# Where nine tap values per output pixel are added: on GpSimd ahead of a product, or inside TensorE by a second product

## The chip, the cores and the metric

The kernel runs on the 8 cores of one Trainium2 chip. Each core works on its own: the weights and the channels are turned so that each core owns 32 of the 256 output channels of the second convolution, and all cores do the first convolution in full. A core has TensorE (matrix products, PE in the rows), VectorE (DVE), ScalarE (ACT), GpSimd (POOL) and SyncE (SP, which only issues transfers here). The metric is the device time of the slowest core, in microseconds (us). The kernel before takes 446.45 us, the median of 3 runs (446.16 to 447.34).

## The reference

An input of 32 images, 256 channels, 28x28 pixels goes through two rounds of the same block. Cut to what matters:

```python
a1 = binary_activation(x, alpha_a1, beta_a1)       # sign(x - beta), scaled and shifted
out = batchnorm(conv3x3(a1, binarize_weight(w1)), g1, b1)
x1 = maxout(out + x, pos1, neg1)
a2 = binary_activation(x1, alpha_a2, beta_a2)
out = batchnorm(conv3x3(a2, binarize_weight(w2)), g2, b2)
return maxout(out + x1, pos2, neg2)
```

`batchnorm` takes mean and variance over all images and pixels of a channel. `binarize_weight` gives sign(w - mean) times a deviation plus the mean, and `binary_activation` a sign plus `beta`. So a convolution falls into three parts: a convolution of signs with signs, the weights' mean times a 3x3 sum of the signs over all channels (the *box sum*), and a value of each tap of the 3x3 kernel, which counts at a pixel only where that tap falls inside the image (the *tap values*; they differ at the border).

## The kernel before, in words

**First phase (up to about 268 us).** For each image ScalarE makes signs, TensorE does the products of the first convolution, ScalarE and VectorE split what comes out, and sums for the first batch norm are gathered. Images are taken in eight groups of four, the *quads*.

**Second phase (about 268 to 421 us), where the change is.** The loop `for m in range(IMAGES + 3 * QUAD)` is written out once in each engine's own queue, and semaphores tie the queues. For image m:

- TensorE (`finish_spread`, L466, with `finish_input`, L515) writes the box-sum and tap-value part of the first convolution to two banks, and adds the input for the upper 128 channels. VectorE (`normalize`, L943) adds the scaled first convolution to it, once for the lower half of the channels (o = 0) and once for the upper (o = 1).
- GpSimd (`add_input`, L1170) adds the input for the lower half. It waits for the semaphore `fin_used` of that image's first `normalize`, and for the input's load.
- ScalarE (`signs2`, L704 and L706) makes two sign patterns of the result, and VectorE (`larger_sign`, L956) takes the larger of the two, three images behind `normalize`. L956 reads two fp16 tiles from SBUF and writes one.

Beside this, the second convolution runs a quad at a time. Its loop position is `g, step = (m - 6) // 4, (m - 6) % 4`. TensorE sums the channels (`channel_sums`, L452), VectorE copies these sums to the tile `vert` (L977), and GpSimd makes the box sums in `box_sums(QUADS + g, part)`: part 0 at step 1 only waits; part 1 at step 2 adds two neighbouring columns to `hor` (L1158) and the third column to the tile `masks`, into `right_sums` (L1159); part 2 at step 3 adds `hor` and `right_sums` into `box` (L1162). Between part 1 and part 2 GpSimd's queue holds the `add_input` of the image of step 3. The last quad's box sum is made by VectorE (`last_box_sums`, L983 to L985). The first phase has the same function with k below 8, where all the parts run at once.

`masks` holds, in rows that the box sums leave at zero, for each tap a picture of 14x28 ones and zeros: one where the tap is inside the image. Adding `masks` to the box sums puts those pictures into the rows of `box`. TensorE then multiplies `box` with `place2`, which holds the weights' means in the box rows and the tap values in the picture rows (`spread2`, L554), once for each half of the rows of an image (r = 0 reads partitions 0 to 63, r = 1 partitions 64 to 127), on top of the sign products of `products2` (L543), which are already in the bank. VectorE copies the sum out (`copy_z2`, L971) and takes statistics (L994).

**The end.** After the last quad's `spread2` the statistics are brought together, TensorE sums them over partitions (L621), a chain of small VectorE instructions gives scale and bias, and the outputs are made and stored (421 to 444 us).

Of the kernel before, what the change touches and what calls it, by code (L numbers as in the profile page):

```python
# [16 lines left out]
IMAGES, CHANNELS, SIDE = 32, 256, 28  # L17
# [6 lines left out]
TILE = ROWS * SIDE  # L24
QUAD = 128 // OWN
QUADS = IMAGES // QUAD
# [47 lines left out]
def binary_resnet_block(nc, x, w1, w2, params, ident16, rows16, const32, out):  # L74
# [5 lines left out]
    with ctx:  # L80
        def sb(name, shape, dt):
            return ctx.enter_context(nc.sbuf_tensor(name, shape, dt))

        def sem(name):
            return ctx.enter_context(nc.semaphore(name))
# [10 lines left out]
        box = sb("box", [128, QUADS, TILE], fp16)  # L96
        place = sb("place", [128, QUAD, HALVES, 128], bf16)
        place2 = sb("place2", [128, 128], bf16)
        D2 = sb("D2", [128, 128], bf16)
        sums = sb("sums", [128, SUMS], fp16)  # L100
        vert = sb("vert", [128, BAND + 4], fp16)
        hor = sb("hor", [128, ROWS, SIDE], fp16)
        masks = sb("masks", [128, ROWS, SIDE], fp16)
# [66 lines left out]
        def z2(g):  # L170
            return conv[:, QUAD * g, :, :].rearrange("p o f -> p (o f)").bitcast(fp32)

        def x1(g):
            return conv[:, QUAD * g + 1, :, :].rearrange("p o f -> p (o f)").bitcast(fp32)

        def spare(g, k):
            return conv[:, QUAD * g + 2 + k, :, :].rearrange("p o f -> p (o f)").bitcast(fp32)
# [5 lines left out]
        def band(flat, start):  # L183

            return flat[:, start:start + BAND].rearrange("p (r c) -> p r c", c=PAD_COLS)[:, :, 0:SIDE]
# [15 lines left out]
        right_sums = sums[:, 0:TILE].rearrange("p (r c) -> p r c", c=SIDE)  # L201

        def z2_bank(g, r):

            k = 2 * g + r
            if k == 2 * QUADS - 1:
                return prod[:, 1, 0, :]
            return prod[:, 2, k % 3, :] if k % 3 < 2 else term[:, 1, :]

        rc = "p (r c) -> p r c"  # L210
# [3 lines left out]
        def final_banks(g):  # L214

            return prod[:, {5: 2, 6: 0, 7: 1}[g], :, :]

        def box_row(j):

            return 32 * (j // PAIR) + BOX_ROWS * (j % PAIR)  # L220
# [55 lines left out]
        pool_step = sem("pool_step")  # L276
        row_step = sem("row_step")
        box_ready = sem("box_ready")
# [94 lines left out]
        def _(pe):  # L373
# [176 lines left out]
            def spread2(g, halves=(0, 1)):  # L550
                pe.wait_ge(box_ready, QUADS + g + 1)
                for r in halves:
                    part = slice(64 * r, 64 * r + 64)
                    last = nc.tensor.matmul(z2_bank(g, r)[:, 0:TILE], place2[part, :], box[part, g, :], start=False,  # L554
                                            stop=True, skip_group_check=True)
                last.then_inc(z2_done if 1 in halves else first_done, 1)
# [32 lines left out]
            for m in range(IMAGES + 3 * QUAD):  # L589

                g, step = (m - START) // QUAD, (m - START) % QUAD
# [31 lines left out]
            for g in ON_PE:  # L623
                pe.wait_ge(z2_copied, QUADS if g == QUADS - 1 else g + 1)
                pe.wait_ge(x1_ready, g + 1)
                for r in range(2):
                    to, part = final_banks(g)[:, r, 0:TILE], slice(TILE * r, TILE * r + TILE)
                    nc.tensor.matmul(to, diagonal, z2(g)[:, part], start=True, stop=False)
                    last = nc.tensor.matmul(to, ident32, x1(g)[:, part], start=False, stop=True)
# [169 lines left out]
        def _(dve):  # L799
            ts, tt, stt = nc.vector.tensor_scalar, nc.vector.tensor_tensor, nc.vector.scalar_tensor_tensor  # L800
# [3 lines left out]
            def link(ins):  # L804

                steps[0] += 1
                ins.then_inc(small_step, 1)
                dve.wait_ge(small_step, steps[0])
# [170 lines left out]
            def last_box_sums():  # L979

                left = COL0 - 1
                dve.wait_ge(chan_copied, 2 * QUADS)
                tt(hor[:, :, :], band(vert, left), band(vert, left + 1), ALU.add)  # L983
                link(tt(right_sums, band(vert, left + 2), masks[:, :, :], ALU.add))
                tt(box[:, QUADS - 1, :].rearrange(rc, c=SIDE), hor[:, :, :], right_sums, ALU.add).then_inc(box_ready, 1)  # L985

            def statistics2(g):
                if g < QUADS - 1:
# [85 lines left out]
            for m in range(IMAGES + 3 * QUAD):  # L1074
                g, step = (m - START) // QUAD, (m - START) % QUAD
# [26 lines left out]
            for k in range(QUADS + AHEAD):  # L1102
                if k < len(ON_VECTOR):
                    g = ON_VECTOR[k]
# [3 lines left out]
                if k >= AHEAD:  # L1108
                    g = k - AHEAD
# [5 lines left out]
        @block.gpsimd  # L1115
        def _(pool):
            tt, copy = nc.gpsimd.tensor_tensor, nc.gpsimd.tensor_copy
            steps = [0]

            def link(ins):  # L1120

                steps[0] += 1
                ins.then_inc(row_step, 1)
                pool.wait_ge(row_step, steps[0])


            def rows2():

                pool.wait_ge(values2_ready, 1)
                pool.wait_ge(rows_ready, 1)  # L1130
                split_parts(boxval2, tapval2.rearrange("p (o t) -> p o t", o=1), 1, copy, tt, link)
                boxes = boxpart[:, 0, :, :].rearrange("p h a -> p (h a)")
                for r in range(2):
                    for j in range(QUAD):
                        at = 64 * r + box_row(j)

                        link(copy(D2[OWN * j:OWN * j + OWN, at:at + BOX_ROWS], boxes[OWN * j:OWN * j + OWN, :]))
                for at, lo, hi in mask_rows:
                    last = copy(D2[:, at:at + hi - lo], tappart[:, 0, :, :].rearrange("p a t -> p (a t)")[:, lo:hi])
                last.then_inc(rows_ready, 1)  # L1140

            def box_sums(k, part=None):

                g, step, left = k % QUADS, 3 * k if k < QUADS else 2 * QUADS + k - 2, COL0 - 1
                if part in (None, 0):
                    pool.wait_ge(chan_copied, k + 1)
                if k >= QUADS and part == 0:

                    pool.wait_ge(fin_term, 2 * QUAD * (k - QUADS + 1))
                if k < QUADS:  # L1150
                    tt(vert[:, 0:BAND], sums[:, 0:BAND], sums[:, PAD_COLS:PAD_COLS + BAND], ALU.add).then_inc(pool_step, 1)  # L1151
                    pool.wait_ge(pool_step, step + 1)
                    tt(vert[:, 0:BAND], vert[:, 0:BAND], sums[:, 2 * PAD_COLS:2 * PAD_COLS + BAND],
                       ALU.add).then_inc(pool_step, 1)
                    pool.wait_ge(pool_step, step + 2)
                if part in (None, 1):

                    tt(hor[:, :, :], band(vert, left), band(vert, left + 1), ALU.add)  # L1158
                    tt(right_sums, band(vert, left + 2), masks[:, :, :], ALU.add).then_inc(pool_step, 1)  # L1159
                    pool.wait_ge(pool_step, step + 3)  # L1160
                if part in (None, 2):
                    tt(box[:, g, :].rearrange(rc, c=SIDE), hor[:, :, :], right_sums, ALU.add).then_inc(box_ready, 1)  # L1162

                    pool.wait_ge(box_ready, k + 1)

            def add_input(m):
                slot = m % V_SLOTS
                pool.wait_ge(half_loaded[0][m % X_SLOTS], 16 * (m // X_SLOTS + 1))
                pool.wait_ge(fin_used, 2 * m + 1)
                tt(late[:, slot, 0, :], late[:, slot, 0, :], xs[:, m % X_SLOTS, 0, :], ALU.add).then_inc(x_added, 1)  # L1170

            for s in range(Q_SLOTS):
                nc.gpsimd.memset(q[:, s, :].bitcast(fp32), 0.0).then_inc(zeroed, 1)
            nc.gpsimd.memset(vert[:, :].bitcast(fp32), 0.0).then_inc(zeroed, 1)
            pool.wait_ge(zeroed, Q_SLOTS + 1)
            pool.wait_ge(masks_loaded, 16)
            for g in range(QUADS):
                box_sums(g)
                if g == 1:
                    rows2()  # L1180

            pool.wait_ge(group_done, GROUPS * IMAGES)
            nc.gpsimd.memset(D_flat[1], 0.0).then_inc(cleared, 1)
            for m in range(IMAGES + 3 * QUAD):
                g, step = (m - START) // QUAD, (m - START) % QUAD
                if m < IMAGES:
                    add_input(m)
                if step and 0 <= g < QUADS - 1:
                    box_sums(QUADS + g, step - 1)
            pool.wait_ge(final_ready, 1)  # L1190
            for g in LINE_BY_POOL:
                pool.wait_ge(normal_ready, ON_VECTOR.index(g) + 1)
                nc.gpsimd.tensor_scalar(spare(g, 0), z2(g), lin2, linbias2, ALU.mult, ALU.add).then_inc(line_ready, 1)  # L1193
# [72 lines left out]
```

## Time and profile before

| | |
|---|---|
| median of 3 runs | 446.45 us |
| profiled execution, its own time | 446.06 us |
| its span, slowest core (core 2) | 444.3 us |
| spans of the eight cores | 440.4 to 444.3 us |
| busy: PE / DVE / ACT / POOL | 377.3 / 400.1 / 341.9 / 145.3 us |

The profiled execution's own time holds 1.8 us more than the span of its slowest core. Busy times are sums over stages in which different engines set the pace, so the second phase is read by itself in the rows below. A row of the timeline has the start of an instruction, its duration, the engine, the line, and output and inputs; where an engine stood idle ahead of it, the row says how long, and for whom. A duration of a TensorE instruction is from its start to the end of its last column, so that rows of neighbouring instructions overlap, and the time that one takes up in a queue of them is the distance of the starts.

### The profile page before, as it was taken

The numbers are of one execution on the slowest core, as the hardware profiler recorded it, in microseconds if no ns is written. First come the engines' busy times: TensorE is split into PE (matmuls) and PEld (weight loads), VectorE is DVE, ScalarE is ACT, GpSimd is POOL, SyncE is SP. The second block draws the span as 40 slices with busy tenths as digits, with TensorE's granted clock in tenths as the row PEclk, the third lists the DMA queues.
The fourth block names the chain that finished last, engine by engine and source line by source line (L and its number), as shares of the span: only waits on it lengthen the run. The fifth ranks groups of instructions, "written<-read, shape, count | busy, mean of one in ns | idle before, by whom it ended". The sixth has DMA issues, their size and how long they took to land. (4 is left out here: it accounts for less than half of the span.)

```text
span 444.3 us, 8401 instructions; the slowest of 8 cores (440.4 to 444.3 us)
## 1 busy us (share of the span) xinstructions
PE 377.3 (85%) x3281; PEld 188.4 (42%) x3281; DVE 400.1 (90%) x630; ACT 341.9 (77%) x430; POOL 145.3 (33%) x137
## 2 busy tenths in 40 slices
PE   0199699999999999999999834889998899888963
PEld 0155355545555455555555412234444344344531
DVE  4579998989989899898998987599999999999786
ACT  1988778788888888888875655889889789789155
POOL 7001204431040310403104004437566475576022
PEclk9999899999999999999999955589999999999968
DMA  7977242424324243242060002776867768651006
GB/s 206 337 206 253 72 147 74 145 75 145 114 104 147 74 145 123 95 146 72 2 215 4 0 1 81 244 214 192 250 180 221 212 179 238 215 151 29 3 37 253
DMA packets 18279, 62.22 MB, mean 140 GB/s; under 512 B 2624, under 2 KB 3008, under 8 KB 18112
## 3 DMA queue, kind: packets, MB, share of 16 engines
q1 hardware_dynamic: 17664, 61.45, 43.5%
q8 instruction: 26, 0.43, 0.4%
q10 hardware_dynamic: 576, 0.24, 0.2%
q14 instruction: 13, 0.11, 0.1%
HBM read 55.26 MB, written 3.21 MB: 132 GB/s over the span
## 5 line engine op out<-in xcount | busy, mean ns | idle before, releaser
L500 PE MATMUL prod<-q,w1t 128*128 128x392 f16 (+3 forms) x1152 | 205.1, 332 | 0.9 <-ACT w1t L726 0.6
L500 PEld LDWEIGHTS prod<-q,w1t 128*128 128x128 f16 x1152 | 107.7, 98 | 85.3 <-issue 14.6
L1170 POOL TENSOR_TENSOR late<-late,xs 128x784 f32<-128x784 f32 x32 | 61.3, 1914 | 71.9 <-DVE late L943 71.4
L704 ACT ACTIVATE q<-late,small 128x784 f16<-128x784 f32 x64 | 66.2, 1035 | 18.8 <-DVE q L956 10.6
L674 ACT ACTIVATE late<-prod 128x784 int16<-128x784 f32 x64 | 52.7, 823 | 28.1 <-PE prod L500 28.0
L943 DVE SCALAR_TENSOR_TENSOR late<-conv,small,prod 128x784 f32<-128x784 int16 x64 | 64.9, 1020 | 8.2 <-PE prod L466 8.1
L906 DVE TENSOR_TENSOR conv<-conv,late 128x1568 int16<-128x1568 int16 x64 | 66.7, 1041 | 0.1
L913 DVE SCALAR_TENSOR_TENSOR late<-conv,term 128x784 f32<-128x784 int16 x60 | 57.9, 965 | 9.5 <-PE term L466 7.9
L706 ACT ACTIVATE w1t<-late,small 128x784 f16<-128x784 f32 x64 | 65.8, 1028 | 0.0
L1151 POOL TENSOR_TENSOR vert<-sums 128x420 f16<-128x420 f16 x8 | 7.3, 910 | 178.2 <-ACT sums L686 178.2
L898 DVE SCALAR_TENSOR_TENSOR late<-late,prod 128x784 int16<-128x784 int16 x64 | 61.8, 965 | 3.9 <-ACT late L674 3.9
L679 ACT ACTIVATE late<-late 128x784 f32<-128x784 f32 x64 | 54.4, 850 | 3.4 <-DVE late L913 3.4
L642 ACT ACTIVATE q<-xs,small 128x1568 f16<-128x1568 f32 x32 | 54.0, 1686 | 0.4 <-DMA xs<-x 0.4
L515 PE MATMUL prod<-xs,c 128*128 128x392 f32 x96 | 43.7, 584 | 11.0 <-DVE late L943 10.9
L956 DVE TENSOR_TENSOR q<-q,w1t 128x1568 f16<-128x1568 f16 x32 | 40.1, 1253 | 0.7 <-ACT w1t L706 0.7
L543 PE MATMUL prod<-q,w2t 128*32 128x378 f16 (+3 forms) x792 | 37.7, 327 | 2.2 <-DVE conv L971 2.2
L674 ACT ACTIVATE conv<-prod 128x784 int16<-128x784 f32 x32 | 26.4, 824 | 16.1 <-PE prod L500 16.1
L898 DVE SCALAR_TENSOR_TENSOR conv<-conv,prod 128x784 int16<-128x784 int16 x32 | 30.9, 966 | 0.5 <-ACT conv L674 0.4
L515 PEld LDWEIGHTS prod<-xs,c 128*128 128x128 f32 x96 | 18.6, 215 | 28.4 <-DVE late L943 19.9
L466 PE MATMUL prod<-box,place 64*128 64x392 f16 x136 | 24.1, 365 | 7.5 <-DVE late L943 6.0
L543 PEld LDWEIGHTS prod<-q,w2t 128*32 128x32 f16 x792 | 19.1, 96 | 15.1 <-issue 3.9
L466 PE MATMUL term<-box,place 64*128 64x392 f16 x120 | 20.7, 341 | 3.5 <-DVE late L913 3.5
(164 smaller groups left out, 356.1 us busy)
## 6 DMA issues: line engine op xcount, KB each, us to landing
xs<-x SPq DMA_DIRECT2D x32, 784.0 KB, 4.4
xs<-x SPq DMA_DIRECT2D x64, 392.0 KB, 4.4
conv<-late SPq DMA_DIRECT2D x32, 98.0 KB, 4.2
out<-conv SPq DMA_DIRECT2D x8, 392.0 KB, 2.6
conv<-w SPq DMA_DIRECT2D x6, 384.0 KB, 8.9
conv<-w SPq DMA_DIRECT2D x1, 1152.0 KB, 17.3
c<-const ACTq DMA_DIRECT2D x1, 128.0 KB, 10.8
masks<-rows SPq DMA_DIRECT2D x1, 98.0 KB, 16.6
```

The source lines that it names most:

```text
L500: last = nc.tensor.matmul(prod[:, i, r, 0:TILE].rearrange(rc, c=SIDE)[:, part[0], part[1]], w1c[:, GROUP_CHUNKS * i + c, :], window(n, h, ...
L515: nc.tensor.matmul(prod[:, 1, r, 0:TILE], ident32, xs[:, m % X_SLOTS, 1, TILE * r:TILE * r + TILE], start=True, stop=False)
L543: last = nc.tensor.matmul(z2_bank(g, r)[OWN * j:OWN * j + OWN, 0:TILE].rearrange(rc, c=SIDE)[:, part[0], part[1]], w2t[:, h, tap, :], wind ...
L674: nc.scalar.activation(to.rearrange("p (r c) -> p r c", r=2), prod[:, i, :, 0:TILE], ACT.Copy, scale=1.0 / PACK).then_inc(upper_ready, 1)
L679: nc.scalar.activation(z[:, o, :], z[:, o, :], ACT.Square, accum_out=zsq[:, o, n:n + 1]).then_inc(squared, 1)
L704: nc.scalar.activation(inner(m)[:, o, :, :], late[:, slot, o, :].rearrange(rc, c=SIDE), ACT.Sign, bias=bias_sign[:, o:o + 1], scale=scale_ ...
L706: last = nc.scalar.activation(other_sign[:, m % 2, o * PIX:(o + 1) * PIX], late[:, slot, o, :], ACT.Sign, bias=bias_sign[:, o:o + 1], scal ...
L898: stt(to.rearrange("p (r c) -> p r c", r=2), up.rearrange("p (r c) -> p r c", r=2), -PACK, prod[:, i, :, 0:TILE], ALU.mult, ALU.add).then_ ...
L906: tt(whole, whole, hl[:, n % 2, i - 1, :, :].rearrange("p o f -> p (o f)"), ALU.add).then_inc(ready, 1)
L913: stt(z[:, o, :].rearrange("p (r c) -> p r c", r=2), conv[:, n, o, :].rearrange("p (r c) -> p r c", r=2), 1.0, bank[:, :, 0:TILE], ALU.mul ...
L943: stt(late[:, slot, o, :].rearrange("p (r c) -> p r c", r=2), conv[:, m, o, :].rearrange("p (r c) -> p r c", r=2), scale[:, o:o + 1], prod ...
L1170: tt(late[:, slot, 0, :], late[:, slot, 0, :], xs[:, m % X_SLOTS, 0, :], ALU.add).then_inc(x_added, 1)
```

## The change

The box sums of the second phase are made without `masks`: the third column is added to `hor` directly. `spread2` multiplies the tile `masks` itself with `place2` and adds that to the bank, ahead of the product with `box`, for each half. The first phase is left as it was.

```diff
@@ spread2 (TensorE)
                 for r in halves:
                     part = slice(64 * r, 64 * r + 64)
+                    flat = masks[part, :, :].rearrange("p r c -> p (r c)")
+                    nc.tensor.matmul(z2_bank(g, r)[:, 0:TILE], place2[part, :], flat, start=False, stop=False,
+                                     skip_group_check=True)
                     last = nc.tensor.matmul(z2_bank(g, r)[:, 0:TILE], place2[part, :], box[part, g, :], start=False,
                                             stop=True, skip_group_check=True)
                 last.then_inc(z2_done if 1 in halves else first_done, 1)
@@ last_box_sums (VectorE)
-                tt(hor[:, :, :], band(vert, left), band(vert, left + 1), ALU.add)
-                link(tt(right_sums, band(vert, left + 2), masks[:, :, :], ALU.add))
-                tt(box[:, QUADS - 1, :].rearrange(rc, c=SIDE), hor[:, :, :], right_sums, ALU.add).then_inc(box_ready, 1)
+                link(tt(hor[:, :, :], band(vert, left), band(vert, left + 1), ALU.add))
+                tt(box[:, QUADS - 1, :].rearrange(rc, c=SIDE), hor[:, :, :], band(vert, left + 2),
+                   ALU.add).then_inc(box_ready, 1)
@@ box_sums (GpSimd)
-                    tt(hor[:, :, :], band(vert, left), band(vert, left + 1), ALU.add)
-                    tt(right_sums, band(vert, left + 2), masks[:, :, :], ALU.add).then_inc(pool_step, 1)
+                    last = tt(hor[:, :, :], band(vert, left), band(vert, left + 1), ALU.add)
+                    if k < QUADS:
+                        last = tt(right_sums, band(vert, left + 2), masks[:, :, :], ALU.add)
+                    last.then_inc(pool_step, 1)
                     pool.wait_ge(pool_step, step + 3)
                 if part in (None, 2):
-                    tt(box[:, g, :].rearrange(rc, c=SIDE), hor[:, :, :], right_sums, ALU.add).then_inc(box_ready, 1)
+                    right = right_sums if k < QUADS else band(vert, left + 2)
+                    tt(box[:, g, :].rearrange(rc, c=SIDE), hor[:, :, :], right, ALU.add).then_inc(box_ready, 1)
```

GpSimd's queue in the second phase, one quad before the change (line, operation, output and inputs, shape, count in a row; `late<-late,xs` is `add_input`):

```order
L1170 TENSOR_TENSOR late<-late,xs 128x784 x3
L1158 TENSOR_TENSOR hor<-vert 128x392
L1159 TENSOR_TENSOR sums<-vert,masks 128x392
L1170 TENSOR_TENSOR late<-late,xs 128x784
L1162 TENSOR_TENSOR box<-hor,sums 128x392
L1170 TENSOR_TENSOR late<-late,xs 128x784 x3
```

The same quad of GpSimd's queue in the changed kernel, whose lines are numbered a little higher:

```order
L1176 TENSOR_TENSOR late<-late,xs 128x784 x3
L1161 TENSOR_TENSOR hor<-vert 128x392
L1176 TENSOR_TENSOR late<-late,xs 128x784
L1168 TENSOR_TENSOR box<-hor,vert 128x392
L1176 TENSOR_TENSOR late<-late,xs 128x784 x3
```

The addition of `masks` is gone, so the `add_input` of step 3 stands right behind `hor`. Seven quads have this; the eighth is VectorE's.

TensorE's queue at the end of the second phase, around the `spread2` of the seventh quad (`masks,place` and `box,place` are the products with `place2`, `sel` are the channel sums, `w2t` the sign products):

```order
 L543 MATMUL prod<-q,w2t 32x13x27 x8
 L452 MATMUL term<-q,sel 32x420 x48
-L554 MATMUL prod<-box,place 128x392 x2
+L555 MATMUL prod<-masks,place 128x392
+L557 MATMUL prod<-box,place 128x392
+L555 MATMUL prod<-masks,place 128x392
+L557 MATMUL prod<-box,place 128x392
 L543 MATMUL term<-q,w2t 32x392 x8
 L543 MATMUL term<-q,w2t 32x13x27 x8
```

Two products become four, one of `masks` ahead of each one of `box`. It is the same for the six quads before; the last quad's two halves, which stand apart from each other in the queue, get one more each.

## Rows read from the trace of the kernel before

**Rows 1.** Stretch of one quad: us, busy us (count) PE, PEld, DVE, ACT, POOL; clock, DMA.
```profile
332.63:350.31 17.68, 15.78 (x223) 7.31 (x222) 17.68 (x21) 15.27 (x16) 10.92 (x7) 1.00 0.69 214
```
**Rows 2.** Timeline of VectorE, line L956: start us, duration us, ...
```profile
309.47 1.48 DVE L956 TENSOR_TENSOR q<-q,w1t 128x1568 f16<-128x1568 f16 x1
...
332.63 0.96 DVE L956 TENSOR_TENSOR q<-q,w1t 128x1568 f16<-128x1568 f16 x1
...
340.11 1.07 DVE L956 TENSOR_TENSOR q<-q,w1t 128x1568 f16<-128x1568 f16 x1
344.80 1.56 DVE L956 TENSOR_TENSOR q<-q,w1t 128x1568 f16<-128x1568 f16 x1
...
397.93 1.56 DVE L956 TENSOR_TENSOR q<-q,w1t 128x1568 f16<-128x1568 f16 x1
```
**Rows 3.** Timeline of GpSimd in the first and third quad of the second phase.
```profile
308.26 1.86 POOL L1170 TENSOR_TENSOR late<-late,xs 128x784 f32<-128x784 f32 x1
310.07 1.67 POOL L1162 TENSOR_TENSOR box<-hor,sums 128x392 f16<-128x392 f16 x1
...
338.47 1.87 POOL L1170 TENSOR_TENSOR late<-late,xs 128x784 f32<-128x784 f32 x1 [1.95 <-DVE late L943]
340.30 1.58 POOL L1158 TENSOR_TENSOR hor<-vert 128x392 f16<-128x392 f16 x1
341.84 0.87 POOL L1159 TENSOR_TENSOR sums<-vert,masks 128x392 f16<-128x392 f16 x1
342.78 1.86 POOL L1170 TENSOR_TENSOR late<-late,xs 128x784 f32<-128x784 f32 x1
344.60 0.93 POOL L1162 TENSOR_TENSOR box<-hor,sums 128x392 f16<-128x392 f16 x1
```
**Rows 4.** Timeline of VectorE, line L943 (normalize), in the same two quads.
```profile
306.58 1.02 DVE L943 SCALAR_TENSOR_TENSOR late<-conv,small,prod 128x784 f32<-128x784 int16 x1
...
334.96 1.02 DVE L943 SCALAR_TENSOR_TENSOR late<-conv,small,prod 128x784 f32<-128x784 int16 x1
...
337.28 1.02 DVE L943 SCALAR_TENSOR_TENSOR late<-conv,small,prod 128x784 f32<-128x784 int16 x1
...
341.10 1.02 DVE L943 SCALAR_TENSOR_TENSOR late<-conv,small,prod 128x784 f32<-128x784 int16 x1
...
347.76 1.02 DVE L943 SCALAR_TENSOR_TENSOR late<-conv,small,prod 128x784 f32<-128x784 int16 x1
```
**Rows 5.** Timeline of TensorE in the third quad, ahead of two normalize instructions.
```profile
332.78 0.34 PE L466 MATMUL prod<-box,place 64*128 64x392 f16 x2
...
344.98 1.55 PE L515 MATMUL prod<-xs,c 128*128 128x392 f32 x4 [1.10 <-DVE late L943]
346.47 0.34 PE L466 MATMUL prod<-box,place 64*128 64x392 f16 x2
```
**Rows 6.** Chain of waits, what ended last: start us, us on the chain, engine, line.
```profile
409.22 3.12 PE prod L543 x62
...
414.46 0.28 PE prod L554 x2
...
418.79 0.27 PE term L554
...
421.10 0.28 PE prod L554
```
**Rows 7.** Timeline of VectorE at the end of the second phase.
```profile
412.17 0.98 DVE L956 TENSOR_TENSOR q<-q,w1t 128x1568 f16<-128x1568 f16 x1 [0.66 <-ACT w1t L706]
...
415.59 0.36 DVE L984 TENSOR_TENSOR sums<-vert,masks 128x392 f16<-128x392 f16 x1
```
**Rows 8.** Timeline of TensorE: twelve products in a row, first phase.
```profile
214.56 2.12 PE L500 MATMUL prod<-q,w1t 128*128 128x392 f16 x12
```
**Rows 9.** Groups by line from 230 us on: count, busy us, mean ns of one, idle before.
```profile
L554 PE MATMUL prod<-box,place 64*128 64x392 f16 x11 | 2.6, 329 | 0.0
...
L554 PEld LDWEIGHTS prod<-box,place 64*128 64x128 bf16 x11 | 0.8, 95 | 0.7 <-issue 0.7
```

## The prediction

> **What bounds the kernel now.** I read the second phase by stretches first. In a quad (332.63 to 350.31 us) VectorE is busy for 17.68 of 17.68 us, ScalarE for 15.27, TensorE for 15.78, GpSimd for 10.92, at full granted clock [rows 1]. So a quad lasts as long as VectorE's queue, and what the change takes from GpSimd (0.87 us a quad) or adds to TensorE counts only through VectorE.
>
> Next the timeline of VectorE by line, looking for instructions of one shape with several durations. L956, the larger of two sign patterns, takes 0.96 us in one place of the quad and 1.07 and 1.56 in others [rows 2]. Call the one of 1.56 us D (344.80); the same stands at the same place of five quads, up to 397.93.
>
> Beside it the timeline of GpSimd [rows 3]. D starts while L1162, the last addition of the box sum, is running (344.60 to 345.53). D's excess over 0.96 is 0.60, so it really worked from 345.40 on, 0.80 us after L1162's start and 0.13 before its recorded end. The one of 1.07 (340.11) starts while L1170 runs (338.47 to 340.34), and would have been let go at 340.22, 1.75 after L1170's start. The other way round, L1158 takes 1.58 us where it is called while L956 works, and L1162 takes 1.67 in the first quad instead of 0.93. So L956 and these GpSimd additions exclude each other; who comes second waits. L943 does not take part: 1.02 us everywhere [rows 4].
>
> Last the chain of waits: from 409.22 to the end of the second phase it runs on TensorE, and the products with the box tile stand on it three times: a pair at 414.46, and two single ones at 418.79 and 421.10, 0.27 to 0.28 us each [rows 6].
>
> **The change part by part.**
>
> *GpSimd, L1159 goes in seven quads.* Its 0.87 us are no saving in themselves, as GpSimd has 6.8 us of idle time in a quad. What counts is when L1162 lets go of VectorE. The queue is L1158, L1159, L1170, L1162. L1170 also waits for its normalize, which ends at 341.10 + 1.02 = 342.12. Where it waits for nothing else, L1170 starts 0.17 after that end (337.28 + 1.02 = 338.30, start 338.47 [rows 3, 4]). So without L1159 it starts at 342.29 and not at 342.78, 0.49 earlier: the normalize is what is late next. L1162 follows to 344.11 and lets VectorE go at 344.11 + 0.80 = 344.91. D, still called at 344.80, then waits 0.11 and takes 1.07. **Gain 0.49 us a quad.**
>
> In the first quad D is called at 309.47 and is held by L1170 itself (started 308.26; D's excess of 0.52 says let go at 309.99, 1.73 later); L1162 then waits for D [rows 2, 3]. There the normalize ends at 306.58 + 1.02 = 307.60 [rows 4], L1170 can start at 307.77, again 0.49 earlier, and lets go at 309.50. D waits 0.03: gain 0.49, if D gets its turn ahead of L1162, which would be called at about 309.58. The third quad shows VectorE going first in such a case: L956 got its turn at 340.22, and L1158, called at 340.30, waited for it. In the opposite order D would wait for L1162 until 310.38, 0.9 instead of 0.52; this quad would lose 0.4, and the sum would be 0.9 smaller. I take the order of the third quad.
>
> The Trainium skill ("SBUF — State Buffer", section "SBUF: two separate sides") calls the port pair that these two engines share an exclusive lock, which whoever starts first keeps for its whole instruction. By that D goes first here too, as in the third quad; but in the rows L1162 let D go 0.13 before its recorded end, which the sum follows.
>
> In the seventh quad it gains nothing: the last run of ScalarE's sign patterns sets the time there, as L956 at 412.17 waits 0.66 us for ScalarE [rows 7]. So six quads: 6 x 0.49 = 2.94 us. Bounds: nothing, if L1170 does not move; 0.60 each, 3.6 in all, if D waits no more at all.
>
> *What could take the gain back inside the quad.* After D comes a normalize at 347.76 that needs TensorE's L466, which ends at 346.47 + 0.34 = 346.81 and hangs on a normalize ahead of D (L515 waited 1.10 for it) [rows 4, 5]. It would be called at 347.27, still 0.46 later. ScalarE's 15.27 us stay below the new 17.19.
>
> *TensorE, two more products in each of seven quads.* Twelve products of 392 columns in a row take 2.12 us with the last one's full length, so (2.12 - 0.33)/11 = 0.16 each, some 0.17 with the gap [rows 8, 9]. The two halves of a pair use different rows of the array and run together, so a pair takes 0.28 on the chain and so does a single one. Now each half has two in the same rows, one behind the other, and the pair grows by two steps, 0.34 us. In the quad that lies ahead of L466 at 332.78, which ends at 333.12, and the normalize that needs it is called at 334.96 [rows 4, 5]: slack 1.84, less 0.49 that VectorE gains and 0.34, leaves 1.0. Hidden, price nothing; without that cover it would be 0.34 a quad.
>
> *TensorE at the end.* Here it is on the chain [rows 6]: 0.34 for the pair at 414.46, 0.17 for each single one: **cost 0.68 us**. Bounds: nothing, if they fall wholly into gaps; or 4 x (0.33 + 0.10) = 1.7, if each waits for its weights and for the end of the one before [rows 9]. I take 0.68, since the row of twelve shows 0.17 for products that follow each other on the same rows of the array.
>
> The Trainium skill ("TensorE: Matmul & The Clock Gate", section "Part 3: Packing small matmuls — row/col tiling") speaks against that: a weight load overlaps a running product only where it goes to other rows of the array, and here the added product and the one behind it share theirs. By that rule each of the four would pay its load of 0.095 us too, the end would cost 1.06 and the time would be 444.6; the row of twelve, which share their rows as well, shows loads that cost nothing.
>
> *VectorE's last box sum* loses one instruction, 0.36 us [rows 7]. It is ready by about 416.4, and TensorE asks for it at 418.7, so it is worth nothing.
>
> **Sum.** -2.94 + 0.68 = -2.26 us, against the profiled execution: 446.06 to 443.8. That execution lies 0.39 below the median of 446.45; on the median's footing 444.2.
>
> **The rivals.**
>
> 1. *Half the gain.* D is let go only partly earlier, or the time won comes back at the normalize behind it, whose cover of 0.46 is about as large as the gain. -1.47 + 0.68 = -0.8: 445.7. For it: the two margins are within 0.05 us of each other. Against: the same distances stand in five quads to 0.02 us.
>
> 2. *D stays as it is.* L1170 waits for its input's load too, and if that load, not the normalize, ends just before 342.78, L1162 stays where it is. Then only the end pays: +0.68, 447.1, no change that can be measured. Against: in the other places L1170 starts right behind its normalize, so the load was there.
>
> 3. *Slower.* The place is TensorE's queue from 414.46 on, the mechanism that a product onto a bank waits for the end of the one before it and its own weights: up to 1.7 us for four. It decides once a product costs over 0.34 and D is not let go (as in 2): then 446.45 + 1.7 = 448.2. With D let go it would have to cost over 0.73 each, which no row comes near.
>
> 4. *More than I count.* The end's products fall into the gaps beside the change of shapes, and D is let go in full: -3.6, 442.9.
>
> **How the numbers follow.** Forecast 0.72, rival 1 0.10, rival 2 0.08, rival 3 0.05, rival 4 0.05. A measurement of this kernel can tell a change of 0.3% (1.3 us) from none. The forecast's own range is 443.4 (gain 0.55 a quad, end 0.3) to 445.2 (gain 0.49, end 1.7); nearly all of it is faster by more than 0.3%, so faster 0.77 with rival 4; rivals 1 and 2 and the forecast's edge are within, 0.18; slower 0.05. The range of 442.9 to 446.0 reaches to rivals 4 and 1 and leaves out 2 and 3.
>
> **What the profile of the changed kernel would show.** D at about 1.07 us in five quads and 0.98 in the first; a quad of 17.2 us instead of 17.7, with VectorE still without idle time; L1170 behind L1158 starting 0.17 after its normalize; the products with the masks hidden in the quads, without a wait of a normalize for L466; the stretch from the last D to the end of the last box product longer by 0.7. The prediction is wrong if D keeps 1.56, if normalize begins to wait for L466, or if the end grows by more than 1 us.

## The result and the profile after

The changed kernel takes 443.56 us (median of 4 runs, 443.10 to 444.06), the kernel before 446.87 (4 runs, 446.16 to 447.34). The ratio is 0.9934, 95% interval 0.9920 to 0.9948: faster by 0.66%. The profiled execution took 444.06 us, with spans of 439.6 to 442.0 us. In the lines below, the additions of `masks` (`sums<-vert,masks`) are gone from GpSimd's second phase, and lines 943, 956, 1158, 1162, 1170 of before are 946, 959, 1161, 1168, 1176.

One quad of the slowest core (core 6), by stretches (us, busy us and count of PE, PEld, DVE, ACT, POOL; clock, DMA):

```profile
332.00:349.15 17.15, 15.90 (x225) 7.38 (x224) 17.15 (x21) 15.27 (x16) 10.05 (x6) 1.00 0.76 235
```

VectorE still has no idle time, but the quad is 0.53 us shorter than in [rows 1]. Where it went stands in VectorE's timeline, in the first quad and in the third:

```profile
309.87 0.99 DVE L959 TENSOR_TENSOR q<-q,w1t 128x1568 f16<-128x1568 f16 x1
...
332.00 0.96 DVE L959 TENSOR_TENSOR q<-q,w1t 128x1568 f16<-128x1568 f16 x1
...
335.27 1.47 DVE L959 TENSOR_TENSOR q<-q,w1t 128x1568 f16<-128x1568 f16 x1
...
339.49 1.06 DVE L959 TENSOR_TENSOR q<-q,w1t 128x1568 f16<-128x1568 f16 x1
340.47 1.02 DVE L946 SCALAR_TENSOR_TENSOR late<-conv,small,prod 128x784 f32<-128x784 int16 x1
...
344.17 1.01 DVE L959 TENSOR_TENSOR q<-q,w1t 128x1568 f16<-128x1568 f16 x1
```

The instruction called D went from 1.56 to 1.01 (344.17), and in the first quad from 1.48 to 0.99; those of 0.96 and 1.06 are as in [rows 2]. The one of 1.47 (335.27) was as long before, though the prediction does not name it; VectorE's timeline of the kernel before has

```profile
335.90 1.46 DVE L956 TENSOR_TENSOR q<-q,w1t 128x1568 f16<-128x1568 f16 x1
```

so the longest hold of larger-sign that is left in the quad is one that the change does not touch. GpSimd's timeline of the changed kernel, in the first quad and in the third, shows why D is shorter, beside [rows 3]:

```profile
309.99 1.60 POOL L1168 TENSOR_TENSOR box<-hor,vert 128x392 f16<-128x392 f16 x1
...
339.68 1.57 POOL L1161 TENSOR_TENSOR hor<-vert 128x392 f16<-128x392 f16 x1
341.66 1.87 POOL L1176 TENSOR_TENSOR late<-late,xs 128x784 f32<-128x784 f32 x1 [0.41 <-DVE late L946]
343.48 0.87 POOL L1168 TENSOR_TENSOR box<-hor,vert 128x392 f16<-128x392 f16 x1
```

The `add_input` behind `hor` now waits 0.41 us for its normalize, whose end is at 340.47 + 1.02 = 341.49, and starts 0.17 later. The box addition starts 0.69 before D is called; before, it started 0.20 before. D is held for 0.05 instead of 0.60.

The end of the second phase, by the chain of waits (start, us on the chain):

```profile
411.68 0.28 PE prod L555 x2
411.96 0.17 PE prod L557 x2
...
416.17 0.27 PE term L555
416.44 0.17 PE term L557
...
418.64 0.27 PE prod L555
418.91 0.18 PE prod L557
419.11 0.58 DVE zst L997
```

Against [rows 6] each of the three places on the chain is longer by one step of 0.17 us, 0.51 in all. The products with the masks (L555) stand where the products with the box stood.

The stages of the second phase put a bound on what else there is. I take three lengths: from the first normalize to the thirteenth larger-sign (the entry), from there to the last larger-sign (the steady part), and from that to the start of the last statistics instruction (the end). Over the eight cores of an execution:

| | entry | steady part | end |
|---|---|---|---|
| before | 60.2 to 61.9 | 79.52 to 79.57 | 9.23 |
| changed | 59.2 to 60.2 | 77.35 to 77.41 | 9.74 |
| e1, products only | 60.2 to 61.1 | 79.52 to 79.58 | 9.74 |
| e2, no masks | 59.2 to 60.1 | 77.32 to 77.40 | 9.22 |
| e3, add elsewhere | 59.0 to 60.0 | 77.22 to 77.27 | 9.74 |
| e4, sign later | 56.5 to 58.1 | 74.71 to 74.74 | 9.74 |
| e5, own product moved | 59.6 to 60.7 | 79.17 to 79.20 | 9.7 to 10.1 |
| e6, masks after sign | 56.6 to 59.8 | 74.73 to 74.76 | 9.2 |
| e7, e5 and e6 | 58.1 to 62.0 | 79.17 to 79.20 | 9.2 to 9.6 |
| e8, sign at once | 55.4 to 58.4 | 73.41 to 73.45 | 9.7 |
| e9, e7 with sign at once | 55.3 to 59.6 | 73.45 to 73.48 | 9.2 |

The steady part is the same on every core of an execution to 0.1 us; it became 2.17 shorter, and the end 0.51 longer. The entry differs by over 1 us from core to core in one execution, so a gain is read better in the other two than in the whole. From the larger-sign at the first quad's step 1 to the last one the eight cores of before take 114.07 to 114.13 us, and those of the changed kernel 110.85 to 110.91: 3.20 less, and 2.69 net of the end. That is 0.60% of the time, inside the interval of the ratio. The rest of the 3.3 us between the medians can't be told from the spread of the runs.

### The profile page after: what moved, and what is told of

Its sections match the earlier page's. It is cut to its first block and busy times, and to the rows that moved or that the text cites. A ratio compares the mean times of both kernels' runs of the same rounds, so it can differ in the third digit from the quotient of the medians.

```text
span 442.0 us, 8425 instructions; the slowest of 8 cores (439.6 to 442.0 us)
## 1 busy us (share of the span) xinstructions
PE 376.8 (85%) x3297; PEld 188.5 (43%) x3297; DVE 399.6 (90%) x629; ACT 341.4 (77%) x430; POOL 138.5 (31%) x130
## 5 line engine op out<-in xcount | busy, mean ns | idle before, releaser
L959 DVE TENSOR_TENSOR q<-q,w1t 128x1568 f16<-128x1568 f16 x32 | 37.7, 1180 | 0.5 <-ACT w1t L709 0.5
```

## The experiments

Two theories stood against each other. *Lock*: VectorE's larger-sign and GpSimd's additions exclude each other (a hold, the time that one of them waits in this way, is counted in its duration, as busy time), so what counts is the moment at which an addition runs. *Load*: GpSimd's work itself, 0.87 us a quad, or TensorE's new products carry the difference. Ratios are to the kernel before, run on the same chip.

**e1_products_only.** The kernel before with the added products alone, so that the tap values enter twice:

```diff
+                    flat = masks[part, :, :].rearrange("p r c -> p (r c)")
+                    nc.tensor.matmul(z2_bank(g, r)[:, 0:TILE], place2[part, :], flat, start=False, stop=False,
+                                     skip_group_check=True)
                     last = nc.tensor.matmul(z2_bank(g, r)[:, 0:TILE], place2[part, :], box[part, g, :], start=False,
```

> TensorE's half of the change alone: the four products with the mask tile stand in spread2, but the box sums still add the masks too, so the tap values enter the second convolution twice. Theory (lock): GpSimd's queue is as before, so the larger-sign instruction ahead of step 0 (D) keeps 1.56 us and a quad 17.7 us; only the stretch from the last larger-sign to the end of the last box product grows, from 9.2 to 9.7 us. Time 0.5 above the kernel before (ratio 1.001). Rival (the gain comes from TensorE's side): D or the quad shrinks here, and the time falls by 2 us or more. Rival (products cost in the quads too): the quad grows beyond 17.7, normalize waits for L466, and the time rises by more than 1.5 us.

Measured: 1.0008 (0.9992 to 1.0025). D keeps its length in VectorE's timeline:

```profile
345.02 1.56 DVE L959 TENSOR_TENSOR q<-q,w1t 128x1568 f16<-128x1568 f16 x1
```

The steady part is that of before and the end is 9.74. TensorE's products cost 0.5 us at the end and nothing in the quads; they carry none of the gain.

**e2_no_masks.** The changed kernel without the added products, so that the tap values are left out of the second convolution:

```diff
-                    flat = masks[part, :, :].rearrange("p r c -> p (r c)")
-                    nc.tensor.matmul(z2_bank(g, r)[:, 0:TILE], place2[part, :], flat, start=False, stop=False,
-                                     skip_group_check=True)
```

> GpSimd's and VectorE's half alone: no masks in the box sums of the second phase and no product with the mask tile, so the tap values are left out of the second convolution. Theory (lock): D at 1.01, a quad of 17.2 us as in the changed kernel, and the end stretch back at 9.2 us: 0.5 us under the changed kernel, some 3.2 under the kernel before (ratio 0.993). Rival (the products carry the gain): D near 1.56, time within 1 us of before. Rival (the products cost in the quads as well, seven times 0.17 or more): more than 1.2 us under the changed kernel.

Measured: 0.9928 (0.9906 to 0.9951). In VectorE's timeline D is short without any product of the masks:

```profile
342.39 1.01 DVE L956 TENSOR_TENSOR q<-q,w1t 128x1568 f16<-128x1568 f16 x1
```

The steady part is the changed kernel's and the end is that of before. e1 and e2 take the change apart into -2.17 in the steady part and +0.51 at the end, with nothing left over in these two stages.

**e3_add_elsewhere.** The dropped addition put back at step 1:

```diff
                     pool.wait_ge(fin_term, 2 * QUAD * (k - QUADS + 1))
+                    tt(right_sums, band(vert, left + 2), masks[:, :, :], ALU.add)
```

> The changed kernel with the dropped addition of GpSimd put back in another place: at step 1 of the quad, where GpSimd is idle, with a result that nothing reads. GpSimd works as long as before, but hor, add_input and the box addition stand as close together as in the changed kernel. Theory (it is the moment of the box addition that counts): D stays at 1.01, a quad at 17.2 us, and the time within 0.3 us of the changed kernel (ratio to before 0.993). Rival (it is GpSimd's work of 0.87 us a quad that costs): D or another larger-sign instruction grows, a quad of 17.7 us, time back at before or 0.5 above.

Measured: 0.9926 (0.9901 to 0.9951). GpSimd's timeline, and the larger-sign D of VectorE in the same quad:

```profile
335.37 1.60 POOL L1153 TENSOR_TENSOR sums<-vert,masks 128x392 f16<-128x392 f16 x1
...
339.16 1.57 POOL L1162 TENSOR_TENSOR hor<-vert 128x392 f16<-128x392 f16 x1
341.15 1.85 POOL L1177 TENSOR_TENSOR late<-late,xs 128x784 f32<-128x784 f32 x1 [0.41 <-DVE late L946]
342.96 0.87 POOL L1169 TENSOR_TENSOR box<-hor,vert 128x392 f16<-128x392 f16 x1
```
```profile
343.66 1.00 DVE L959 TENSOR_TENSOR q<-q,w1t 128x1568 f16<-128x1568 f16 x1
```

GpSimd does the same operations as before, and the steady part is even 0.13 shorter than the changed kernel's (larger-sign at step 3 takes 1.04 instead of 1.06). The addition in its new place is itself made to wait (1.60 instead of 0.87), which costs nothing, as GpSimd has time there. So load is out: it is the moment that counts. The median of e3, 442.79, lies 2.7 us under the 15 runs of the kernel before beside it (445.51), close to the 2.69 of the traces; those 15 runs lie 1.4 under the four of the result, so part of the 3.3 there comes from these four.

**e4_sign_later.** If a hold depends on the moment only, moving VectorE's instruction must do as well as moving GpSimd's. larger-sign at steps 2 and 3 goes behind the first normalize:

```diff
+                late_sign = step in (2, 3) and m < IMAGES
-                if 0 <= m - 3 < IMAGES:
+                if 0 <= m - 3 < IMAGES and not late_sign:
                     larger_sign(m - 3)
                 if m < IMAGES:
                     normalize(m, 0)
+                if 0 <= m - 3 < IMAGES and late_sign:
+                    larger_sign(m - 3)
```

> The changed kernel with VectorE's larger-sign instruction put behind the first normalize of its step, at steps 2 and 3 of each quad; GpSimd's queue is untouched. Theory (lock): the instruction at step 2, 1.47 us in the changed kernel because add_input of the image before still runs, is called 0.94 us later, when GpSimd has let go, and takes 0.97; the one at step 3 falls from 1.07 to 0.97. A quad of 16.5 to 16.6 us instead of 17.2, six or seven quads: 3.5 to 4.5 us under the changed kernel, ratio to before 0.984. Rival (the length belongs to the instruction's place or data): 1.47 stays, no change. Rival (another engine is the bound by then): the instruction is short, but VectorE waits in normalize for TensorE or in larger-sign for ScalarE, and the quad stays above 16.9 us, under 2 us gained.

Measured: 0.9839 (0.9808 to 0.9870). VectorE's timeline, steps 2, 3 and 0, and the two `add_input` that now wait instead:

```profile
333.12 0.96 DVE L959 TENSOR_TENSOR q<-q,w1t 128x1568 f16<-128x1568 f16 x1
...
336.83 0.96 DVE L959 TENSOR_TENSOR q<-q,w1t 128x1568 f16<-128x1568 f16 x1
...
340.48 0.97 DVE L959 TENSOR_TENSOR q<-q,w1t 128x1568 f16<-128x1568 f16 x1
...
343.78 1.71 DVE L969 SCALAR_TENSOR_TENSOR conv<-conv,prm 128x784 f32<-128x784 f32 x1
```
```profile
333.37 2.44 POOL L1179 TENSOR_TENSOR late<-late,xs 128x784 f32<-128x784 f32 x1 [0.55 <-DVE late L946]
335.76 0.84 POOL L1164 TENSOR_TENSOR hor<-vert 128x392 f16<-128x392 f16 x1
337.08 2.44 POOL L1179 TENSOR_TENSOR late<-late,xs 128x784 f32<-128x784 f32 x1 [0.48 <-DVE late L946]
```

From the third quad to the sixth all of larger-sign is at 0.96 to 0.97. The same two engines do the same work; the wait of 0.6 stands on GpSimd (2.44 instead of 1.87), which can afford it. A quad takes 16.50 us.

**e5_own_moved.** Another instruction with two SBUF inputs, L969 (`own_maxout`), is held too (1.71 above). It was moved, and larger-sign at step 1 was put behind the first normalize as well, which here means behind the copy of the channel sums. Against e4:

```diff
-                late_sign = step in (2, 3) and m < IMAGES
+                late_sign = step in (1, 2, 3) and m < IMAGES
...
+                if step == 0 and 0 <= g - 1 < QUADS:
+                    own_maxout(g - 1)
                 if m < IMAGES:
                     normalize(m, 0)
-                if 0 <= m - 3 < IMAGES and late_sign:
-                    larger_sign(m - 3)
-                if step == 0 and 0 <= g < QUADS:
-                    own_branch(g)
                 if step == 1 and 0 <= g < QUADS:
                     copy_channel_sums2(g)
...
+                if 0 <= m - 3 < IMAGES and late_sign:
+                    larger_sign(m - 3)
...
-                if step == 0 and 0 <= g < QUADS:
-                    own_maxout(g)
+                if step == 3 and 0 <= g < QUADS:
+                    own_branch(g)
```

> e4_sign_later with the other held instruction moved as well: L969, the two-input product of the own branch, takes 1.70 us at the end of step 0 because add_input runs, and 1.03 where GpSimd is idle. Its first part goes to the end of step 3, the product behind the larger-sign instruction of the next step 0, and larger-sign stands behind the first normalize at step 1 too. Theory (lock): the product falls to 1.03 and VectorE's queue to 15.8 us a quad. But TensorE is busy for 15.9 of the 16.5 us of e4's quad and waits for VectorE 0.5 only, so TensorE is the bound next: a quad of 16.0 to 16.2, normalize waiting for L466, 2 to 3 us under e4. Rival (the product is long for another reason): 1.70 stays and the time is e4's. Rival (the lock moves: add_input, now in front of other instructions, holds larger-sign at step 1): larger-sign at step 1 grows by 0.5 or more, the gain is under 1 us.

Measured: 1.0006 (0.9987 to 1.0025), all the gain lost. VectorE's and GpSimd's timelines:

```profile
344.15 1.02 DVE L969 SCALAR_TENSOR_TENSOR conv<-conv,prm 128x784 f32<-128x784 f32 x1
345.09 2.90 DVE L946 SCALAR_TENSOR_TENSOR late<-conv,small,prod 128x784 f32<-128x784 int16 x3
347.92 0.58 DVE L980 CAST vert<-term 128x420 f16<-128x420 f32 x1
348.43 2.40 DVE L959 TENSOR_TENSOR q<-q,w1t 128x1568 f16<-128x1568 f16 x1
```
```profile
346.28 3.71 POOL L1179 TENSOR_TENSOR late<-late,xs 128x784 f32<-128x784 f32 x2 [3.67 <-DVE late L946]
```

The product fell to 1.02 as expected, but the second rival holds: two `add_input` run back to back (346.28 to 349.99), because the copy L980 left the second one 0.5 us in which to be first. larger-sign waits 1.44. A quad takes 17.27 us, 0.77 more than in e4, and the seventh quad up to the last larger-sign 10.1 instead of 8.7. The theory was right and my order of instructions wrong, as e8 shows.

**e6_masks_after_sign.** e4 with the masks added by GpSimd again, at a place where it was idle, and no products with the masks:

```diff
+                    tt(whole, whole, masks[:, :, :], ALU.add).then_inc(box_ready, 1)
...
+                if step == 0 and 0 <= g - 1 < QUADS - 1:
+                    pool.wait_ge(q2_ready, min(m - 2, IMAGES - 1))
+                    box_sums(QUADS + g - 1, 3)
                 if m < IMAGES:
                     add_input(m)
```

> e4_sign_later with the masks added by GpSimd again and TensorE's products with the mask tile taken out: the box addition is made as in the changed kernel, and the masks are added to the box behind the larger-sign instruction of the next step 0, ahead of that step's add_input, where GpSimd is idle and VectorE runs normalize. The last quad's box sum on VectorE is made as in the kernel before. Theory: VectorE is held nowhere more than in e4, a quad stays at 16.5 us, and the end stretch falls by the 0.5 us that the four products cost there: 0.5 under e4. Rival (the 0.86 us of the addition push add_input and its input back): add_input at step 0 starts late, the product of the own branch is held longer than 1.70, the quad grows by 0.3 or more and the time ends 1.5 us above e4 or more.

Measured: 0.9822 (0.9798 to 0.9847). Steady part as e4, the end at 9.2. The addition waits for larger-sign and lies ahead of the `add_input` of step 0, in GpSimd's timeline:

```profile
340.27 0.93 POOL L1176 TENSOR_TENSOR box<-box,masks 128x392 f16<-128x392 f16 x1 [1.17 <-DVE q L957]
341.30 2.10 POOL L1183 TENSOR_TENSOR late<-late,xs 128x784 f32<-128x784 f32 x1
```

The intervals of e4 and e6, which ran on two chips, overlap; by the traces the 0.5 us of the end is saved.

**e7_both.** e5 and e6 together.

> e5_own_moved and e6_masks_after_sign together, with the masks added behind the own product at step 0. Theory: TensorE, the bound of e5, has 0.17 us less in each quad, so the quad falls from e5's by up to 0.17, and the end stretch by 0.5: 1 to 1.7 us under e5. Rival (add_input at step 0 comes late behind the masks and holds larger-sign at step 1): the quad is no shorter than e5's or longer, and the time is e5's or above.

Measured: 0.9994 (0.9979 to 1.0009). larger-sign at step 1 takes 2.41 and a quad 17.27, as in e5. So of the 1 to 1.7 us that were expected under e5 only the end shows, 9.2 us on five cores and 9.5 to 9.6 on three, and the quad is no shorter, as the rival has it. The rival's reason is not shown: e5 has the same hold without the added masks.

**e8_sign_at_once.** e5 with larger-sign ahead of the copy at step 1:

```diff
                     normalize(m, 0)
-                if step == 1 and 0 <= g < QUADS:
-                    copy_channel_sums2(g)
                 if 0 <= m - 3 < IMAGES and late_sign:
                     larger_sign(m - 3)
+                if step == 1 and 0 <= g < QUADS:
+                    copy_channel_sums2(g)
```

> e5_own_moved with one pair swapped: at step 1 larger-sign stands right behind the first normalize, ahead of the copy of the channel sums. In e5 the copy let the next add_input start first, right behind the one of the image before, and larger-sign waited 1.44 us for it (2.40 us). Theory (lock, and whoever asks first gets it): larger-sign at step 1 takes 1.0 to 1.1 us, the own product stays at 1.03, VectorE's queue is 15.9 us a quad and TensorE with its 15.95 is level with it: a quad of 16.0 to 16.2 and 2 to 3 us under e4_sign_later, ratio to before 0.975 to 0.979. Rival (add_input of the image before is still running, and the next one follows it at once): larger-sign at step 1 keeps over 1.5 us, a quad above 16.4, time at e4's or above.

Measured: 0.9820 (0.9798 to 0.9843). VectorE and GpSimd in the same place as above:

```profile
343.55 2.90 DVE L946 SCALAR_TENSOR_TENSOR late<-conv,small,prod 128x784 f32<-128x784 int16 x3
346.37 1.06 DVE L959 TENSOR_TENSOR q<-q,w1t 128x1568 f16<-128x1568 f16 x1
```
```profile
344.74 4.42 POOL L1179 TENSOR_TENSOR late<-late,xs 128x784 f32<-128x784 f32 x2 [3.68 <-DVE late L946]
```

One swap takes larger-sign from 2.40 to 1.06 and a quad from 17.27 to 16.17 us: VectorE asks 0.5 us earlier and is served between the two `add_input`. The quad is as expected and the steady part is 1.3 us under e4, but the time is not: the ratio was to be 0.975 to 0.979, and the interval overlaps with that of e4. The start of the second phase (269.0 to 271.8 us) and the entry (55.4 to 58.4), which differ from core to core by more than is won, cover it.

**e9_both_at_once.** The same swap in e7.

> The same swap in e7_both: the masks are added by GpSimd behind the own product at step 0, and TensorE has no product with the mask tile. Theory: as e8, with TensorE shorter by 0.17 a quad and the end stretch by 0.5: 0.5 to 1.5 us under e8. Rival (the addition of the masks makes add_input at step 0 late, and larger-sign at step 1 waits for it): larger-sign at step 1 longer than in e8 by 0.3 or more, the time at e8's or above.

Measured: 0.9790 (0.9763 to 0.9817), the lowest median of the study (436.68 us): masks added by GpSimd in an idle place, no product added to TensorE. Its interval overlaps with that of e8. The end is 0.5 under e8, but the quad is the same 16.17: TensorE's 0.17 did not come out of it, and the rest of the 1.5 us between the medians is not in the quads. What sets 16.17 was not settled; in e8 VectorE is busy for 16.03 us of a quad and TensorE for 15.92. Its entry goes with the granted clock: two cores of one execution from 275 to 295 us (columns as above):

```profile
275.00:280.00 5.00, 3.89 (x9) 1.60 (x10) 2.41 (x3) 4.77 (x6) 1.87 (x2) 0.67 0.84 220
280.00:285.00 5.00, 3.64 (x16) 1.29 (x14) 4.71 (x6) 3.58 (x4) 3.81 (x2) 1.00 0.96 257
...
290.00:295.00 5.00, 5.00 (x54) 2.13 (x56) 4.43 (x6) 5.00 (x6) 2.92 (x2) 1.00 0.73 209
```
```profile
275.00:280.00 5.00, 3.72 (x8) 1.33 (x9) 2.40 (x4) 5.00 (x6) 2.22 (x2) 0.50 0.80 260
280.00:285.00 5.00, 4.09 (x10) 1.60 (x11) 3.29 (x4) 3.37 (x5) 2.44 (x1) 0.65 0.76 198
...
290.00:295.00 5.00, 4.40 (x26) 1.54 (x22) 3.25 (x5) 5.00 (x7) 2.79 (x2) 0.53 0.53 125
```

The first core (2) is back at the full granted clock, 2.4 GHz, in the stretch from 280 us on and has an entry of 55.4 us; the second (5) has a mean of 0.65 of it there and of 0.53 from 290 to 295, which is the lower level of 1.2 GHz nearly throughout, and needs 59.6. Ahead of that, from 255 to 275 us, TensorE was busy for 1.1 to 3.1 of every 5 us on these two cores, and the granted clock was 0.50 from 270 to 275. Over the eight cores the entries stand in the order of the mean granted clock from 275 to 300 us: 55.3 to 55.4 us at 0.91 to 0.93, 56.9 at 0.86, 58.4 at 0.75, 59.6 at 0.69 to 0.70. That is 4 us, as much as some of these edits gain. No run varies the clock alone, so this order is all that there is for the clock as the cause.

## Why the prediction was right, and where its sizes were off

The time fell by 0.66% (3.3 us between the medians, 2.69 by the traces) where 0.51% (2.26 us) was forecast; the measured median is inside the range. Point by point:

- *VectorE's queue sets the quad.* Right: no idle time in a quad before and after, 17.68 to 17.15 us where 17.2 was forecast.
- *L1170 starts 0.17 behind its normalize once L1159 is gone.* Right (341.49 and 341.66). "What is late next" was the normalize, as forecast.
- *D takes 1.07.* Too long: 1.01. The step that failed is the release "0.80 after L1162's start": the new box addition reads `vert` in place of `right_sums` and takes 0.87 instead of 0.93, and D is let go 0.74 after its start. That is 0.06 in five quads, 0.3 in all. Why the addition with `vert` is shorter is open.
- *The first quad gains 0.49.* Right (1.48 to 0.99). L956 had its turn ahead of the box addition, which waited (1.60 us). In e8, too, the one that waits gets its turn ahead of the other engine's next instruction. The Trainium skill ("SBUF — State Buffer", section "SBUF: two separate sides") gives the shared ports to whoever starts first, for the whole instruction; the order in these rows agrees, while D is let go 0.13 ahead of the recorded end of the addition, before and after.
- *The seventh quad gains nothing.* Right: the last larger-sign still waits for ScalarE, on core 2 0.54 us instead of 0.66. That wait hid a loss which the prediction feared for the first quad and did not look for here: the box addition now starts ahead of larger-sign (404.75 and 404.84; before, 409.81 and 409.08), which is held for 1.62 us instead of 1.48.
- *Hidden in the quads.* Right: e1 has the steady part of before. VectorE's shorter last box sum is worth nothing, as said: it waits 1.33 us for TensorE's first half after that.
- *0.68 at the end.* Too much: 0.51. The step that failed is "the pair grows by two steps". It grows by one, 0.17; the two single ones grow by 0.17 each, as forecast. The rows for it are under the last heading. The loads cost nothing, as the prediction assumed: the steps on the chain are 0.17, the 0.16 to 0.17 of the row of twelve. By the rule of the Trainium skill ("TensorE: Matmul & The Clock Gate", section "Part 3: Packing small matmuls — row/col tiling"), that a load overlaps a running product only on other rows of the array, the prediction's estimate of the end was 1.06; the measured 0.51 is against it.

Both misses go the same way, and together they are the 0.4 us between -2.26 and the -2.69 that the traces show. Rivals 1, 2 and 3 are out: D is held for 0.05 only and nothing of it comes back in the quad, no load of an input is late, and a product costs 0.17. Rival 4 had the gain of the quads nearly right (3.2 against its 3.6), but the end's products did not fall into gaps.

## What to carry to other kernels

When one instruction of one shape shows several durations, lay the other engine's timeline beside it: here the excess of each is the rest of a GpSimd instruction, and since it counts as busy time, no wait in the profile shows it. What GpSimd costs VectorE is here a matter of when each of its instructions starts (e3), not of its busy time, and it can be won by moving either of the two (the change and e4), even by an instruction that comes 0.5 us sooner (e8), or lost again (e5). The wait that e4 puts on GpSimd, which has slack, costs nothing.

## What was not expected of the hardware

The four products of a quad stand in TensorE's queue as masks r=0, box r=0, masks r=1, box r=1. In its timeline both products with the masks start together, and both with the box 0.16 to 0.17 us later (changed kernel, third quad, where `prod` is r=0 and `term` is r=1; PEld is the load of the weights):

```profile
348.08 0.33 PE L555 MATMUL prod<-masks,place 64*128 64x392 f16 x1
348.09 0.33 PE L555 MATMUL term<-masks,place 64*128 64x392 f16 x1
348.25 0.33 PE L557 MATMUL prod<-box,place 64*128 64x392 f16 x1
348.25 0.33 PE L557 MATMUL term<-box,place 64*128 64x392 f16 x1
```
```profile
348.09 0.09 PEld L557 LDWEIGHTS prod<-box,place 64*128 64x128 bf16 x1
```

So the third of the queue does not wait for the second, which starts only about 0.16 us after the first; the halves go forward side by side. That is why the pair cost one step and not two. The first two share both rows of the array and a bank, and these rows do not tell which of the two makes the second wait. The weights of the second are loaded (348.09 to 348.18) while the first, on the same rows of the array, runs until 348.41. The Trainium skill ("TensorE: Matmul & The Clock Gate", section "Part 3: Packing small matmuls — row/col tiling") has products start strictly in the order of the queue, and a load overlap a running product only on other rows; these rows differ from both, and the measurement decides.
